# Local attention: three input buffers instead of two, its stage written out, and its first three chunks loaded during the token projections

**Profiler page.** One profiled execution on the slowest core, in us unless ns is written; L12 is line 12 of the kernel. 1 busy time (PEld: TensorE's weight loads), 2 busy tenths in 40 slices (PEclk: granted clock), 3 DMA queues, 4 the chain that ended last, 5 costly groups with the idle time before them and its releaser, 6 DMA issues. The chain is left out here.

```text
span 4916.5 us, 97539 instructions
## 1 busy us (share of the span) xinstructions
PE 4247.8 (86%) x34400; PEld 2493.6 (51%) x34400; DVE 3103.5 (63%) x5255; ACT 2411.7 (49%) x3724; POOL 486.3 (10%) x394
## 2 busy tenths in 40 slices
PE   6949889899454999999999999999998688874995
PEld 3537666656443444444444444455544344443994
DVE  3226656566555777777777777777774387874333
ACT  1114444455222455555555555555555366654662
POOL 0000000000000000000000000000000356632331
PEclk9979999999776899999999999999999899987996
DMA  3453444356334102020110202020001323214436
GB/s 124 119 118 74 94 88 87 89 172 210 104 99 104 37 39 57 30 57 31 49 46 31 57 30 58 30 57 39 30 31 41 104 83 101 89 45 138 126 92 188
DMA packets 290177, 392.84 MB, mean 80 GB/s; under 512 B 84755, under 2 KB 264783, under 8 KB 280946
## 3 DMA queue, kind: packets, MB, share of 16 engines
q1 hardware_dynamic: 265442, 290.29, 22.5%
q10 hardware_dynamic: 12592, 69.02, 3.4%
q0 software_dynamic: 11776, 28.14, 1.7%
HBM read 193.42 MB, written 193.85 MB: 79 GB/s over the span
## 5 line engine op out<-in xcount | busy, mean ns | idle before, releaser
L1524 ACT ACTIVATE kprob<-kscore 128x896 f32<-128x896 f32 x1400 | 1278.2, 917 | 948.4 <-PE kscore L1478 948.4
L1554 DVE TENSOR_REDUCE kpart<-kmps 128x1 f32<-128x448 f32 x2744 | 1580.5, 620 | 255.1 <-PE kmps L1462 248.3
L1488 PE MATMUL kacc<-kprob,kvs 128*64 128x448 f32 x5600 | 1303.9, 543 | 10.0 <-ACT kprob L1524 10.0
L1462 PE MATMUL kmps<-kks,kqs 96*64 96x448 f16 x5488 | 924.2, 359 | 27.1 <-DMA kvs<-scratch_gv 25.8
L1478 PE MATMUL kscore<-kqs,kks 97*64 97x448 f16 x5600 | 773.6, 354 | 14.1 <-DMA kqs<-kmt 7.8
L1462 PEld LDWEIGHTS kmps<-kks,kqs 96*64 96x64 f16 x5488 | 318.8, 109 | 504.6 <-DVE kpart L1554 213.9
L1478 PEld LDWEIGHTS kscore<-kqs,kks 97*64 97x64 f16 x5600 | 325.0, 110 | 455.7 <-issue 321.3
L1488 PEld LDWEIGHTS kacc<-kprob,kvs 128*64 128x64 f32 x5600 | 381.3, 137 | 239.8 <-ACT kprob L1524 103.3
L650 PE MATMUL hscore<-hnaug,hcaug 128*112 128x280 f32 x896 | 256.2, 429 | 96.4 <-DMA hnaug<-in_onehot_dram 46.8
L583 ACT COPY hprobT<-htps 100x448 f32<-100x448 f32 x224 | 109.2, 535 | 325.8 <-PE htps L665 325.7
L650 PEld LDWEIGHTS hscore<-hnaug,hcaug 128*112 128x112 f32 x896 | 155.7, 184 | 162.7 <-issue 100.8
(11 more groups left out here) (266 smaller groups left out, 5359.6 us busy)
## 6 DMA issues: line engine op xcount, KB each, us to landing
scratch_xrows<-kfill ACTq DMA_DIRECT2D x56, 1040.0 KB, 3.9
ext<-scratch_xrows SPq DMA_DIRECT2D x56, 260.0 KB, 3.1
hcaug<-scratch_caug SPq DMA_DIRECT2D x28, 462.0 KB
cy<-scratch_yrows SPq DMA_DIRECT2D x28, 448.0 KB, 12.5
hnaug<-scratch_nmap SPq DMA_DIRECT2D x28, 434.0 KB
hvwin<-scratch_vmap SPq DMA_DIRECT2D x112, 100.0 KB
kqs<-scratch_gq SPq DMA_DIRECT2D x48, 196.0 KB, 5.9
kks<-scratch_gk SPq DMA_DIRECT2D x24, 392.0 KB, 7.5
```

What stands on the lines that cost most here:

```text
L1462: last = nc.tensor.matmul(mps[h * QT:(h + 1) * QT, m % NMB, 0:CHUNK], qs[target][0:SPLIT, chunk, h, j * QT:(j + 1) * QT], ks[target][0:SPL ...
L1488: ins = nc.tensor.matmul(acc[at:at + 2 * HD, 0:CHUNK], vs[s][:, kt, h, :, :].rearrange("p a d -> p (a d)"), prob[:, kt % NPB, h, :], start ...
L1524: nc.scalar.activation(prob[:, kt % NPB, :, :], score[:, kt % 2, :, 0:CHUNK], ACT.Exp, scale=float(HD) ** -0.5).then_inc(expd, 1)
L1554: nc.vector.tensor_reduce(part[:, j, kc:kc + 1], mps[:, m % NMB, 0:CHUNK], AX.X, ALU.max).then_inc(reduced, 1)
```

**Starting point.**

| | us |
|---|---|
| time, median of three (lowest to highest) | 4924.43 (4918.21 to 4934.37) |
| profiled execution: time / span in the trace | 4918.25 / 4916.5 |
| PE / DVE / ACT busy over the span | 4247.8 / 3103.5 / 2411.7 |
| first scores of local attention issued | 1259.4 |
| last product of local attention issued | 1569.2 |

**Reference program.**

```python
def local_mha(x, in_w, in_b, out_w, out_b, nh):      # nh = 4, WINDOW = 5, HALF = 2
    q, k, v = qkv_proj(x, in_w, in_b)
    kp = jnp.pad(k, ((0, 0), (HALF, HALF), (0, 0)))
    vp = jnp.pad(v, ((0, 0), (HALF, HALF), (0, 0)))
    k_win = jnp.stack([kp[:, j:j + Sq] for j in range(WINDOW)], axis=2)
    v_win = jnp.stack([vp[:, j:j + Sq] for j in range(WINDOW)], axis=2)
    ...
    scores = jnp.einsum('bshd,bswhd->bshw', q, k_win) / np.sqrt(hd).astype(np.float32)
    idx = jnp.arange(Sq)[:, None] + jnp.arange(-HALF, HALF + 1)[None, :]
    valid = (idx >= 0) & (idx < Sq)
    scores = jnp.where(valid[None, :, None, :], scores, -jnp.inf)
    attn = jax.nn.softmax(scores, axis=-1)
    o = jnp.einsum('bshw,bswhd->bshd', attn, v_win).reshape(Bq, Sq, D)
    return o @ out_w.T + out_b
```

**Modification.** The input buffers of local attention are allocated ahead of both stages, with three sets instead of two. In the token projections, GpSimd clears what has to be zero in them and SyncE, ahead of its last pair of chunks, issues the identity and the loads of chunks 0 to 2. The wait for the projections' stores moves from the end of that block to the head of SyncE's part of local attention. There SyncE issues the loads of chunk c+3 when chunk c is finished, and the chunks and tiles are written out on all engines, with constants for what the loop kept in registers.

```diff
+LBUF = 3
+
 def token_projections(nc, io, sc):
+    with ExitStack() as ctx:
+        sb = lambda n, s, d=F32: ctx.enter_context(nc.sbuf_tensor(n, s, d))
+        sem = lambda n: ctx.enter_context(nc.semaphore(n))
+        q = sb("lqb", [P, LBUF, 2, CT, CHUNK])
+        k = sb("lkb", [P, LBUF, CT, CHUNK + 2 * HALF])
+        val = sb("lvb", [LKEY, LBUF, TPC, C])
+        mask = sb("lmaskb", [TILE, LBUF, TPC, LKEY])
+        ident = sb("lident", [P, P])
+        ones = sb("lones", [P, LHD])
+        inputs = (q, k, val, mask, ident, ones)
+        ld_w, ld, consts = sem("l_ld_w"), [sem(f"l_ld{i}") for i in range(LBUF)], sem("l_consts")
+        stored, zeroed = [sem(f"i_stored{i}") for i in range(2)], sem("i_zeroed")
+        project_tokens(nc, io, sc, inputs, ld_w, ld, consts, stored, zeroed)
+        attend_locally(nc, io, sc, inputs, ld_w, ld, consts, stored, zeroed)
+
+def load_local(nc, io, sc, sp, inputs, ld, c):
+    q, k, val, mask = inputs[:4]
+    x = c % LBUF
+    for h in range(2):
+        rows = slice(h * LHD, (h + 1) * LHD)
+        sp.dma_start(q[rows, x, h, :, :], chan(sc["lq"])[rows, :, c * CHUNK:(c + 1) * CHUNK]).then_inc(ld[x], 16)
+    sp.dma_start(k[:, x, :, :], chan(sc["lk"])[:, :, c * CHUNK:(c + 1) * CHUNK + 2 * HALF]).then_inc(ld[x], 16)
+    rows = sc["lv"][c * CHUNK:(c + 1) * CHUNK + 2 * HALF, :]
+    windows = bass.AP(rows.tensor, rows.offset, [[C, LKEY], [TILE * C, TPC], [1, C]])
+    sp.dma_start(val[:, x, :, :], windows).then_inc(ld[x], 16)
+    sp.dma_start(mask[:, x, :, :], io["lmask"][c]).then_inc(ld[x], 16)
...
-                peeled(sp, NI, body)
+                body(0)
+                with sp.Fori(1, NI - 1) as i:
+                    body(i)
+                sp.dma_start(inputs[4][:, :], io["ident"]).then_inc(l_ld_w, 16)
+                sp.wait_ge(zeroed, 64)
                 for half in range(2):
-                    sp.wait_ge(stored[half], 16 * NSTORE * NI)
-                sp.wait_ge(zeroed, 64)
+                    sp.wait_ge(stored[half], 16 * NSTORE * 2)
+                for c in range(LBUF):
+                    load_local(nc, io, sc, sp, inputs, l_ld, c)
+                body(NI - 1)
+
+            @block.gpsimd
+            def _(g):
+                nc.gpsimd.memset(inputs[5][:, :], 1.0).then_inc(l_consts, 1)
+                for x in range(2):
+                    g.wait_ge(l_consts, x + 1)
+                    nc.gpsimd.memset(inputs[0][(1 - x) * LHD:(2 - x) * LHD, :, x, :, :], 0.0).then_inc(l_consts, 1)
...
+def attend_locally(nc, io, sc, inputs, ld_w, ld, consts, p_stored, zeroed):
...
-                load(0, 0)
-                load(1, 1)
...
-                        ge(sp, (normed, (c + 1) * TPC), tick=tick)
-                        sp.dma_start(chan(sc["lo"])[:, :, bass.ds(c * CHUNK, CHUNK)], o[:, half, :, :]).then_inc(stored[half], 16)
-                        if unless_last(i, NI):
-                            load(c + 2, half)
+                for half in range(2):
+                    sp.wait_ge(p_stored[half], 16 * 9 * NI)
+                for c in range(NCHUNK):
+                    sp.wait_ge(normed, (c + 1) * TPC)
+                    sp.dma_start(chan(sc["lo"])[:, :, c * CHUNK:(c + 1) * CHUNK], o[:, c % 2, :, :]).then_inc(stored[c % 2], 16)
+                    if c + LBUF < NCHUNK:
+                        load_local(nc, io, sc, sp, inputs, ld, c + LBUF)
...
-                peeled(t, NI, body)
-                weigh(NCHUNK * TPC - 1, 1, TPC - 1)
+                scores(0)
+                for n in range(NT):
+                    if n + 1 < NT:
+                        scores(n + 1)
+                    transposes(n)
+                    if n:
+                        weigh(n - 1)
+                weigh(NT - 1)
```

More of the change, by code:

```diff
@@ L788, in _, with project_tokens @@
                 finish(U * STEPS - 1, NI - 1, 1, TILES - 1, 1)
+LBUF = 3
 def token_projections(nc, io, sc):
+    with ExitStack() as ctx:
[23 more added lines that the diff above has]
+    sp.dma_start(mask[:, x, :, :], io["lmask"][c]).then_inc(ld[x], 16)
+def project_tokens(nc, io, sc, inputs, l_ld_w, l_ld, l_consts, stored, zeroed):
     with ExitStack() as ctx:
@@ L829, in token_projections @@
         ev_a, ev_d = sem("i_ev_act"), sem("i_ev_dve")
-        stored = [sem(f"i_stored{i}") for i in range(2)]
-        zeroed = sem("i_zeroed")
         tick = sem("i_tick")
@@ L1081, in local_attention @@
 def local_attention(nc, io, sc):
+    pass
+def attend_locally(nc, io, sc, inputs, ld_w, ld, consts, p_stored, zeroed):
     NI = NCHUNK // 2
-    STEPS = 2 * TPC
     NLOAD = 5
@@ L1094, in local_attention @@
         sem = lambda n: ctx.enter_context(nc.semaphore(n))
[L1095 to L1100, removed]
+        q, k, val, mask, ident, ones = inputs
         sm = sb("lsm", [TILE, 2, 2, 2, LKEY])
@@ L1110, in local_attention @@
         acc = pb("lacc", [P, 2, 2, 2 * P])
[L1112 to L1115, removed]
+        scored, added, maxed, expd, t_done, t_out, weighed, normed, reduced, inverted = (
+            sem("l_" + n) for n in ("scored", "added", "maxed", "expd", "t_done", "t_out", "weighed", "normed", "reduced", "inverted"))
         stored = [sem(f"l_stored{i}") for i in range(2)]
@@ L1118, in local_attention @@
         order = [(h % 2) * 2 + h // 2 for h in range(LHEADS)]
[L1120 to L1129, removed]
+        NT = NCHUNK * TPC
         with nc.Block() as block:
@@ L1133, in _ @@
             def _(sp):
[L1134 to L1145, removed]
-                load(0, 0)
-                load(1, 1)
-                def body(i):
-                    for half in range(2):
-                        c = 2 * i + half
-                        ge(sp, (normed, (c + 1) * TPC), tick=tick)
-                        sp.dma_start(chan(sc["lo"])[:, :, bass.ds(c * CHUNK, CHUNK)], o[:, half, :, :]).then_inc(stored[half], 16)
-                        if unless_last(i, NI):
-                            load(c + 2, half)
-                peeled(sp, NI, body)
+                for half in range(2):
[5 more added lines that the diff above has]
+                        load_local(nc, io, sc, sp, inputs, ld, c + LBUF)
                 for half in range(2):
@@ L1163, in _, with scores @@
             def _(t):
-                def scores(n, half, tile, i):
+                def scores(n):
+                    c, tile = divmod(n, TPC)
+                    x = c % LBUF
                     if tile == 0:
-                        ge(t, (ld[half], (i + 1) * (16 * NLOAD)))
+                        ge(t, (ld[x], (c // LBUF + 1) * (16 * NLOAD)))
                     ge(t, (added, n - 1))
@@ L1169, in scores, with transposes @@
                         last = nc.tensor.matmul(score[0:TILE, tile % 2, h % 2, h // 2 * LKEY:(h // 2 + 1) * LKEY],
-                                                q[:, half, h % 2, h // 2, tile * TILE:(tile + 1) * TILE],
-                                                k[:, half, h // 2, tile * TILE:tile * TILE + LKEY], start=True, stop=True)
+                                                q[:, x, h % 2, h // 2, tile * TILE:(tile + 1) * TILE],
+                                                k[:, x, h // 2, tile * TILE:tile * TILE + LKEY], start=True, stop=True)
                     last.then_inc(scored, 1)
-                def transposes(n, half, tile):
+                def transposes(n):
+                    tile = n % TPC
                     ge(t, (expd, (n + 1) * LHEADS),
@@ L1180, in transposes, with weigh @@
                     last.then_inc(t_done, 1)
-                def weigh(n, half, tile):
+                def weigh(n):
+                    c, tile = divmod(n, TPC)
                     ge(t, (t_out, n + 1),
@@ L1186, in weigh @@
                         at = h % 2 * LHD
-                        for part, w in ((0, val[:, half, tile, h * LHD:(h + 1) * LHD]), (1, ones[0:LKEY, :])):
+                        for part, w in ((0, val[:, c % LBUF, tile, h * LHD:(h + 1) * LHD]), (1, ones[0:LKEY, :])):
                             last = nc.tensor.matmul(acc[at:at + LHD, tile % 2, part, h // 2 * TILE:(h // 2 + 1) * TILE], w,
@@ L1228, in _, with maxima @@
                 exps(0, 0)
[L1230 to L1236, removed]
+                for n in range(NT):
+                    if n + 1 < NT:
+                        exps(n + 1, (n + 1) % TPC)
+                    copy(n, n % TPC)
             @block.vector
             def _(v):
-                def maxima(n, half, tile, i):
+                def maxima(n):
+                    c, tile = divmod(n, TPC)
                     if tile == 0:
-                        ge(v, (ld[half], (i + 1) * (16 * NLOAD)))
+                        ge(v, (ld[c % LBUF], (c // LBUF + 1) * (16 * NLOAD)))
                     ge(v, (scored, n + 1),
@@ L1247, in maxima @@
                                             score[0:TILE, tile % 2, :, 0:2 * LKEY].rearrange("p r (g k) -> p r g k", g=2),
```

(15 more changed lines are left out.)

**Outcome.** Change in run time: -2.5%.

The kernel after takes 4804.81 us (median of four runs, 4800.01 to 4810.24) against 4929.0 us for the kernel before (median of four). The ratio is 0.9751, with a 95% interval of 0.973 to 0.9772: faster by about 123 us. The traced executions differ by 4916.5 - 4798.4 = 118.1 us in their spans.

What follows compares the result with a forecast made beforehand. The prediction took local attention to be bound by the landing of its inputs, not by an engine. Savings of 110 us (chunk waits) and 10 us (stage start) took 4924.4 to 4804 us, with 4786 to 4826 holding 8 times in 10.

Steps and rivals of the forecast that it cites:

- Main cause: Local attention: a third input buffer removes each chunk's 8.5 us wait for loads; 13 periods save 110 us.
- 5 us in hand: Local attention loads: a third buffer gives each 13.7 us more against a lack of 8.5, leaving some 5 us.
- The chunk's work: Local attention on DVE: undisturbed tiles follow each other in 3.42 us, 13.7 us for the four of a chunk.
- The start of the stage: Projections to scores: both waits leave, last stores issued perhaps 8 us later, scores start near 1249; 10 us gained.
- the 1235 of the prediction: End of projections on PE, put at 1235; scores start at 1259.4, so 24 us without PE work.
- The sum: Whole kernel: 110 + 10 = 120 us saved, from 4924.4 to 4804 us.
- the large term: Local attention: the 110 us from removing the chunks' waits for loads, 13 x 8.5.
- The way to end slower: Local attention: instruction starvation, low PE clock; tile 5.4 plus 0.6 us, stage 336 instead of 310, 4945 us; slower 0.02.

**Why the prediction was right, and where a term was off.**

**Main cause.** It was predicted that the wait of each chunk for its inputs goes with the third set, since a chunk had 13.7 us of work in a period of 22.15. That is what happened, and it is the cause of the measured outcome: with two sets of inputs and everything else of the change kept, the kernel took 4910.0 us instead of 4804.8, and a chunk 22.1 us instead of 13.25. The period times 13 gives 13 x (22.15 - 13.25) = 115.8 us of the 118.1 us between the traces. The prediction spread the wait over 13 periods. It falls in 12: before, twelve intervals between chunk stores average 22.93 us and the last is 12.9, and after, the twelve average 13.27. The sum comes out the same, 12 x (22.93 - 13.27) = 115.9 us.

**Why two sets still waited.** The prediction described the third set as one more chunk of work to hide a load behind. The runs show a sharper mechanism. PE is given the scores of the next chunk ahead of the last two weighted sums of this one, so a chunk could not end until the next one's loads had landed; and its end issued the loads after that. The time from load to scores (12.8 us), the pipeline's tail (9.7 us) and the issue of the chunk's store (0.4 us) thus stood in a ring, 23.0 us a turn in the kernel with two sets, with all engines dry in part of it. A third set makes the ring span two chunks: 23.0 us for two is less than the 26.5 us of work, by 3.5 us, where 5 us in hand were predicted. The ring can also be cut: with two sets, but q, k and mask requested when the last tile's mask had been added, and v at the chunk's end with a wait of its own, a chunk took 13.24 us and the kernel 4791.3. The Trainium skill, in "Trainium Kernel Development and Optimization", section Best Practices, advises to double-buffer so that transfers overlap with compute; the traces of before agree only in part, as PE still sat idle for some 9 us of each 23 with two buffers.

**The chunk's work.** Predicted 13.7 us a chunk from one interval of 3.42 us; measured 13.25, 3.31 to 3.32 a tile. This gave 13 x 0.43 = about 6 us more than forecast. The interval that I took was one of the loop's longer ones; the trace of before also holds tiles of 3.31 us:

```profile
1327.69 0.63 DVE L1246 TENSOR_TENSOR lsm<-lscore,lmaskb 112x464 f32<-112x464 f32 x1
...
1331.00 0.63 DVE L1246 TENSOR_TENSOR lsm<-lscore,lmaskb 112x464 f32<-112x464 f32 x1
```

Written out alone, the kernel had 3.31 to 3.32 in nearly every undisturbed tile and took 4925.3 us, as before. What a looped stage with three sets would take wasn't tried.

**The start of the stage was mis-sized.** Predicted: 24 us without PE work shrink to 14, since the last stores are issued some 8 us later and the scores start near 1249; 10 us come from there. Measured: SyncE ended its stores at 1257.5 us instead of 1239.7, that is 16 us later when set against the end of the projections' work, which itself lay 1.8 us later in this trace. PE's gap fell from 26.1 to 23.1 us, 3 us. (PE's last projection ended at 1233.3 before; the 1235 of the prediction was the edge of a stretch.) I had the order of issue right and reckoned the hold from traffic; but while SyncE was held at issuing the mask loads of the second and third chunk (7.83 and 8.25 us) the transfers ran at only 147 GB/s, against 289 and 309 after it. With only chunk 0 loaded early, PE's gap was 6.6 us, plus 5.5 us of wait for chunk 1, and the kernel took 4788.5 us. With no early loads it was 26.6 us and 4810.1. The Trainium skill's "Perfetto Trace Analysis", section DMA Optimizations, suggests separate issuing engines for inputs and outputs; here both went through SyncE and the stores were held behind the loads, and what splitting them over two engines gives, no run here shows.

**The sum.** 110 + 10 = 120 us were forecast, 115.8 + 3.0 = 118.8 read from the stage. The projections ended 1.8 us later and what follows the stage took 1.0 us less, which gives the 118.1 us between the spans; the medians differ by 124. The two misses, 6 us up and 7 us down, nearly cancelled: that the time was met to within 1 us is luck, the mechanism of the large term is not. From PE's last projection to the start of the last product of local attention, the traces give:

| kernel | stage, us | median time, us |
|---|---|---|
| before | 336.0 | 4929.0 |
| written out alone | 334.4 | 4925.3 |
| two sets, two chunks loaded early | 325.3 | 4910.0 |
| three sets, no early loads | 219.8 | 4810.1 |
| after | 217.1 | 4804.8 |
| two sets, q, k and mask released early | 206.5 | 4791.3 |
| three sets, one chunk loaded early | 204.9 | 4788.5 |

The kernel before took 4925.8 and 4928.0 us where it was measured again beside the others. The stages behind this one, the same in all seven, took 3346 to 3361 us in these traces. So a difference of a few us between two of the medians is not a measure of the change, and the stage is.

**The way to end slower.** It was feared that the written-out code starves the engines of instructions and leaves PE at its low clock. This did not come true: the granted clock was 0.98 in the middle of the stage, and VectorE 96% busy there (152.85 of 160 us). The price put on it, 4945 us, doesn't follow from its own terms either: a stage of 336 instead of 310 us on top of 4924.4 is 4950.

**What to carry to other kernels.**

- When a double-buffered stage still waits for its loads, look for what sets a load off. If a chunk's end stands in program order behind the first work of the next chunk, load and tail add up to the period; free each buffer at its own last reader, or add a set.
- Compare landing time plus tail with the work of a chunk: 23.0 us of ring against 13.25 us of work needed a second chunk in the ring, no more.
- Loads issued early by the engine that also issues the last stores are paid in its time. Issue early what the next stage's first step needs, and look at when that engine leaves the block.

**What the runs showed of the hardware.**

A transfer's issue can hold the issuing engine far longer than its own usual time. In the kernel after, SyncE was held longest at the instruction behind the v windows (464 KB): with the mask issued behind v, the mask's issue took 2.47 to 8.25 us. Issued ahead of v it took 0.46 to 1.25 us, in the kernel that requests q, k and the mask early and v at the chunk's end; there the hold of 7.72 us fell on the projections' store that came behind the second v. Here are tile view and timeline of that kernel:

```profile
L821 SPq DMA_DIRECT2D lmaskb<-in_lmask_dram x14: 459/466/1253, 1215.1 to 1408.9; - x14
```

```profile
1220.48 1.25 SPq L821 DMA_DIRECT2D lmaskb<-in_lmask_dram  x1
1221.78 0.61 SPq L825 DMA_DIRECT2D lvb<-scratch_lv  x1
1222.43 7.72 SPq L913 DMA_DIRECT2D scratch_xl<-ixl  x1
```

What is still queued has a part in it. The mask load is the same each time, and behind v it was held 2.1 to 4.9 us when no other chunk's loads had been issued just ahead, but 7.8 to 9.6 us when they had (8.18 us for the second chunk at the head of the stage before, 7.83 and 8.25 for the second and third in after, 9.61, 8.65, 9.32, 9.15 and 9.01 in the other runs). Whether the number of v's pieces matters too, these runs don't tell. The Trainium skill's "Perfetto Trace Analysis", section DMA Instruction — HWDGE (DVE, Sync), says that such a slice covers the issue and not the movement of the data; the traces agree, with slices of 0.4 to 3 us for loads that let the scores start 12.8 us after the first of them.
